# Last butterflies in the down product's tile order, and eight output and base buffers in an 8-core attention and FFN layer

### Which function is being tuned?

```python
x = layernorm(x)                                  # called xn below
out = x + attention(xn) + ffn(xn)                 # x: (2, 4096, 2048)

def ffn(input):                                   # hidden 2048, inner 8192
    x = fwht(input * SU_ug) / 64
    x_up   = x @ W_up.T   * (Wscale_ug[:8192] * 64)
    x_gate = x @ W_gate.T * (Wscale_ug[8192:] * 64)
    x = fwht(silu(x_gate) * x_up * SU_dp) / 64    # Walsh-Hadamard over 8192
    return x @ W_down.T * (Wscale_dp * 64)

def fwht(x):                                      # h = 1, 2, 4, ... n/2
    a, b = halves of each block of 2h;  a, b = a + b, a - b
```

### What was edited?

The order of j becomes `JORDER`, and the down weights are laid out in it. The loop takes up to six butterflies a round in place of four, and the last round takes none; what is left is cut into lists, one for each j in the new order, with what that j's tile of the last group needs and no more. The first eight tiles are read back five products before the end of the loop's products. The first of the steps between groups is done for four j (`EARLY`) ahead of the last tiles. Results and base have eight buffers each, the base's in memory that the loop no longer uses.

```diff
+JORDER = [0, 8, 4, 12, 2, 10, 6, 14, 1, 9, 5, 13, 3, 11, 7, 15]
 def _butterflies():
-        rounds.append(waiting[:4])
-        waiting = waiting[4:]
-    return rounds, waiting
+        if n < NG - 1:
+            rounds.append(waiting[:6])
+            waiting = waiting[6:]
+    late, taken = [], set()
+    def need(t, s):
+        if s < 0:
+            return []
+        mine = []
+        for x in waiting:
+            if t in x and x[1] - x[0] == 1 << s and x not in taken:
+                mine += need(x[0], s - 1) + need(x[1], s - 1) + [x]
+                taken.add(x)
+        return mine if mine else need(t, s - 1)
+    for j in JORDER:
+        late.append(need(48 + j, 3))
+    return rounds, late
...
-        bbuf = [snap(k) for k in range(4)]
-        obuf = [snap(k) for k in range(4, 8)]
+        bbuf = [tmp.bitcast(F32)[:, k * 512:(k + 1) * 512] for k in range(4)]
+        bbuf += [lb.bitcast(F32)[:, k * 512:(k + 1) * 512] for k in range(2)]
+        bbuf += [loraA_s.bitcast(F32)[:, k * 512:(k + 1) * 512] for k in range(2)]
+        obuf = [snap(k) for k in range(8)]
...
-            if m == 7 and q in (1, 2):
+            if m == 4 and q in (1, 2):
...
+        EARLY = [plan_pairs([(j, 16 + j)]) for j in JORDER[0:4]]
+        for k, j in enumerate(JORDER):
+            LATE.append(plan_pairs(late[k]))
+            QUAD.append(plan_pairs(([] if k < 4 else [(j, 16 + j)]) + [(32 + j, 48 + j)])
+                        + plan_pairs([(j, 32 + j), (16 + j, 48 + j)]))
+            READY.append(steps.n)
...
 # SyncE
-            sy.wait_ge(t_g, 7 * NG)
-            for j in range(16):
+            for k in range(16):
+                if k == 0:
+                    sy.wait_ge(t_g, 7 * NG - 5)
+                if k == 4:
+                    sy.wait_ge(t_g, 7 * NG)
                 for q in range(2):
...
-                if e >= 4:
-                    sy.wait_ge(v_do, e - 3)
+                if e >= 8:
+                    sy.wait_ge(d_out[tt], 16 * og)
...
-            for e in range(32):
-                og, tt = divmod(e, 8)
-                sy.wait_ge(v_do, e + 1)
-                sy.dma_start(out=out_d[...], in_=obuf[e % 4]).then_inc(d_out[e % 4], 16)
-                if e + 4 < 32:
-                    load_base(e + 4)
+            for og in range(4):
+                for tt in range(8):
+                    sy.wait_ge(v_do, 8 * og + tt + 1)
+                    sy.dma_start(out=out_d[...], in_=obuf[tt]).then_inc(d_out[tt], 16)
+                if og < 3:
+                    for tt in range(8):
+                        load_base(8 * og + 8 + tt)
...
 # VectorE
-            pairs(TAIL)
-            for j in range(16):
-                v.wait_ge(d_rl[j], 32)
-                pairs(QUAD[j][0])
-                pairs(QUAD[j][1])
+            for k in range(4):
+                v.wait_ge(d_rl[k], 32)
+                pairs(EARLY[k])
+            v.wait_ge(a_zh, 4 * NG)
+            for k in range(16):
+                if k >= 4:
+                    v.wait_ge(d_rl[k], 32)
+                pairs(LATE[k])
+                pairs(QUAD[k])
...
-                    if e >= 4:
-                        v.wait_ge(d_out[e % 4], 16 * (e // 4))
-                    v.tensor_mul(obuf[e % 4], dbank[tt], ...).then_inc(v_dm, 1)
+                        if og >= 1:
+                            v.wait_ge(d_out[tt], 16 * og)
+                        v.tensor_mul(obuf[tt], dbank[tt], ...).then_inc(v_dm, 1)
```

More of the change, by code:

```diff
@@ L172, in build_nc @@
         d_rl = [sem(f"d_rl{j}") for j in range(16)]
-        d_wsc, d_base, d_out = sem("d_wsc"), [sem(f"d_base{k}") for k in range(4)], [sem(f"d_out{k}") for k in range(4)]
+        d_wsc, d_base, d_out = sem("d_wsc"), [sem(f"d_base{k}") for k in range(8)], [sem(f"d_out{k}") for k in range(8)]
         d_w = [sem(f"d_w{k}") for k in range(4)]
@@ L309, in build_nc @@
         zplace += [xq[:, k * 1024:(k + 1) * 1024] for k in range(10)]
-        rplace = [yq[:, k * 1024:(k + 1) * 1024] for k in range(16)]
+        rplace = [yq[:, k * 1024:(k + 1) * 1024] for k in (0, 1, 2, 3, 8, 9, 10, 11, 4, 5, 6, 7, 12, 13, 14, 15)]
         rplace += [xq[:, 12288 + k * 1024: 13312 + k * 1024] for k in range(4)]
@@ L407, in item @@
             return hg, r // 4, r % 4
-        rounds, left_over = _butterflies()
+        rounds, late = _butterflies()
         at_place = {16 * q + i: 16 * (q % 2) + i for q in range(2) for i in range(16)}
@@ L453, in build_nc @@
                 first_place[t] = at_place[t]
-            PLAN.append(plan_pairs(rounds[n]))
-            if m == 7 and q in (1, 2):
+            if n < NG - 1:
+                PLAN.append(plan_pairs(rounds[n]))
+            if m == 4 and q in (1, 2):
                 for t in range(16 * (q - 1), 16 * q):
                     spilled[t] = (at_place[t], made[t])
-        TAIL = plan_pairs(left_over)
         SPILL_ORDER = sorted(spilled, key=lambda t: spilled[t][1])
-        for j in range(16):
-            at_place[j], at_place[16 + j] = 34 + 2 * j, 35 + 2 * j
+        for k, j in enumerate(JORDER):
+            at_place[j], at_place[16 + j] = 34 + 2 * k, 35 + 2 * k
             made[j] = made[16 + j] = 0
-        QUAD = []
-        for j in range(16):
-            QUAD.append((plan_pairs([(j, 16 + j), (32 + j, 48 + j)]), plan_pairs([(j, 32 + j), (16 + j, 48 + j)]), steps.n))
+        EARLY = [plan_pairs([(j, 16 + j)]) for j in JORDER[0:4]]
+        LATE, QUAD, READY = [], [], []
+        for k, j in enumerate(JORDER):
+            LATE.append(plan_pairs(late[k]))
+            QUAD.append(plan_pairs(([] if k < 4 else [(j, 16 + j)]) + [(32 + j, 48 + j)])
+                        + plan_pairs([(j, 32 + j), (16 + j, 48 + j)]))
+            READY.append(steps.n)
         ztile = dict(at_place)
@@ L512, in prog_sync @@
             sy.dma_start(out=mx.bitcast(F32), in_=wsc_d).then_inc(d_wsc, 16)
-            sy.wait_ge(t_g, 7 * NG)
             sy.wait_ge(d_sp[0], 256)
             sy.wait_ge(d_sp[1], 256)
-            for j in range(16):
+            for k in range(16):
[3 more added lines that the diff above has]
+                    sy.wait_ge(t_g, 7 * NG)
                 for q in range(2):
-                    t = 16 * q + j
-                    sy.dma_start(out=zplace[34 + 2 * j + q], in_=zscr_d[t * 128:(t + 1) * 128, :]).then_inc(d_rl[j], 16)
+                    t = 16 * q + JORDER[k]
+                    sy.dma_start(out=zplace[34 + 2 * k + q], in_=zscr_d[t * 128:(t + 1) * 128, :]).then_inc(d_rl[k], 16)
@@ L520, in prog_sync @@
             sy.wait_ge(d_bs, 512)
-            sy.wait_ge(v_g21, NG)
+            sy.wait_ge(v_z, 2 * NG)
             def load_base(e):
                 og, tt = divmod(e, 8)
-                if e >= 4:
-                    sy.wait_ge(v_do, e - 3)
-                sy.dma_start(out=bbuf[e % 4], in_=base_d[tt * 128:(tt + 1) * 128, og * 512:(og + 1) * 512]).then_inc(
-                    d_base[e % 4], 16)
-            for e in range(4):
-                load_base(e)
-            for e in range(32):
-                og, tt = divmod(e, 8)
-                sy.wait_ge(v_do, e + 1)
-                sy.dma_start(out=out_d[tt * 128:(tt + 1) * 128, og * 512:(og + 1) * 512],
-                             in_=obuf[e % 4]).then_inc(d_out[e % 4], 16)
-                if e + 4 < 32:
-                    load_base(e + 4)
@@ L539, in prog_sync @@
-            for k in range(4):
-                sy.wait_ge(d_out[k], 128)
+                if e >= 8:
+                    sy.wait_ge(d_out[tt], 16 * og)
+                sy.dma_start(out=bbuf[tt], in_=base_d[tt * 128:(tt + 1) * 128, og * 512:(og + 1) * 512]).then_inc(
+                    d_base[tt], 16)
+            for e in range(8):
+                load_base(e)
+            for og in range(4):
+                for tt in range(8):
+                    sy.wait_ge(v_do, 8 * og + tt + 1)
+                    sy.dma_start(out=out_d[tt * 128:(tt + 1) * 128, og * 512:(og + 1) * 512],
+                                 in_=obuf[tt]).then_inc(d_out[tt], 16)
+                if og < 3:
+                    for tt in range(8):
+                        load_base(8 * og + 8 + tt)
@@ L543, in prog_gpsimd @@
+            for tt in range(8):
+                sy.wait_ge(d_out[tt], 64)
         def prog_gpsimd(gp):
@@ L864, in prog_tensor @@
             for og in range(4):
-                for j in range(16):
+                for j, tile in enumerate(JORDER):
                     w = ("d", 8 * og + j // 2, 0)
@@ L869, in prog_tensor @@
                     if og == 0:
-                        t.wait_ge(v_bt, QUAD[j][2])
+                        t.wait_ge(v_bt, READY[j])
                     for tt in range(8):
@@ L882, in prog_tensor @@
                         for q in range(4):
-                            mm = t.matmul(dbank[tt], zplace[ztile[16 * q + j]][:, tt * 128:(tt + 1) * 128],
+                            mm = t.matmul(dbank[tt], zplace[ztile[16 * q + tile]][:, tt * 128:(tt + 1) * 128],
```

(26 more changed lines are left out.)

### What does the profiler show before the change?

One profiled execution on the slowest core, in us unless ns is written; L12 is line 12 of the kernel. 1 busy time (PEld: TensorE's weight loads), 2 busy tenths in 40 slices (PEclk: granted clock), 3 DMA queues, 4 the chain that ended last, 5 costly groups with the idle time before them and its releaser, 6 DMA issues.

```text
span 2205.7 us, 30820 instructions; the slowest of 8 cores (2185.3 to 2205.7 us)
## 1 busy us (share of the span) xinstructions
PE 2022.6 (92%) x10146; PEld 956.9 (43%) x10344; DVE 1085.2 (49%) x1984; ACT 724.4 (33%) x1283; POOL 96.6 (4%) x162
## 2 busy tenths in 40 slices
PE   4779799999998998999999999999995898989897
PEld 2333355455554443444444444444442343434343
DVE  6535563563654555455555666566666941010101
ACT  4453365665664440333333333333332000000000
POOL 2000000000002100000000000000000000000000
PEclk9879899999999999999999999999998999999899
DMA  9423421420325239644456545644447446464642
GB/s 243 87 73 77 96 39 21 77 37 15 65 41 163 45 61 225 140 93 78 86 96 146 94 77 115 134 79 94 77 88 177 127 76 131 77 137 77 134 77 67
DMA packets 48810, 211.81 MB, mean 96 GB/s; under 512 B 7504, under 2 KB 7888, under 8 KB 29072
## 3 DMA queue, kind: packets, MB, share of 16 engines
q0 software_dynamic: 20864, 134.75, 34.1%
q1 hardware_dynamic: 27792, 75.07, 10.7%
HBM read 315.18 MB, written 29.36 MB: 156 GB/s over the span
## 4 chain that ended last, share of the span: by engine, by line
PE 81%; DVE 6%; DMA 5%; issue 5%; ACT 2%; DVEq 0%; SPq 0%; ACTq 0%
PE sc L772 27%; PE pj L649 11%; PE sc L883 9%; PE tv L772 7%; PE pj L641 7%; PE pj L883 5%; PE tv L883 4%; DMA out<-ao 2%; PE tv L677 2%; PE tv L685 1%; PE pj L845 1%; ACT tmp L1309 1%; DMA xq<-xs 1%; DVE sc L1009 1%; PE pj L765 1%
## 5 line engine op out<-in xcount | busy, mean ns | idle before, releaser
L649 PE MATMUL pj<-hreg,war 128*128 128x512 bf16 x1273 | 298.8, 388 | 1.4 <-DMA war<-wqT 0.7
L649 PEld LDWEIGHTS pj<-hreg,war 128*128 128x128 bf16 x1280 | 125.3, 100 | 151.9 <-issue 15.1
L772 PE MATMUL sc<-yq,war 128*128 128x512 bf16 x752 | 175.0, 379 | 0.8
L1229 DVE TENSOR_TENSOR ao<-sc,mx 128x512 f32<-128x512 f32 x16 | 11.0, 687 | 333.8 <-PE sc L883 333.3
L641 PE MATMUL pj<-war,hreg 128*128 128x512 bf16 x764 | 173.0, 379 | 0.4 <-issue 0.3
L1009 DVE CUSTOM_DVE_ANT_0 sc<-sc,mx 128x640 f32<-128x640 f32 x128 | 106.6, 833 | 114.3 <-PE sc L667 114.3
L883 PE MATMUL sc<-war,hreg 128*128 128x512 bf16 x368 | 142.0, 386 | 0.9 <-issue 0.2
L1156 DVE SCALAR_TENSOR_TENSOR tmp<-sc,wu_s,ao 128x512 bf16<-128x512 f32 x96 | 71.9, 749 | 113.1 <-PE sc L772 65.7
L883 PE MATMUL sc<-war,yq 128*128 128x512 bf16 x245 | 96.1, 392 | 28.9 <-DVE hreg L1175 28.9
L772 PE MATMUL sc<-yq,mx 128*128 128x512 bf16 x501 | 120.0, 379 | 0.6
L772 PEld LDWEIGHTS sc<-yq,war 128*128 128x128 bf16 x768 | 75.2, 98 | 90.6
(11 more groups left out here) (228 smaller groups left out, 3362.4 us busy)
## 6 DMA issues: line engine op xcount, KB each, us to landing
war<-wupT POOLq DMA_DIRECT2D x32, 1024.0 KB, 7.8
war<-wgT POOLq DMA_DIRECT2D x32, 1024.0 KB, 7.7
war<-wdT POOLq DMA_DIRECT2D x32, 1024.0 KB, 7.7
hreg<-xs SPq DMA_DIRECT2D x8, 1024.0 KB, 8.3
war<-wqT POOLq DMA_DIRECT2D x8, 1024.0 KB, 8.4
war<-wkT POOLq DMA_DIRECT2D x8, 1024.0 KB, 14.7
war<-wvT POOLq DMA_DIRECT2D x8, 1024.0 KB, 7.8
ao<-base SPq DMA_DIRECT2D x32, 256.0 KB, 7.8
```

The lines of the kernel that those rows point to most:

```text
L649: t.matmul(bank, wslot(w)[:, d * 256 + (i % 2) * 128: d * 256 + (i % 2) * 128 + 128], h_at(seg, d), start=(d == 0), stop=False)
L772: mm = t.matmul(bank, left[:, d * 128:(d + 1) * 128], right[:, d * 512:(d + 1) * 512], start=(first and d == 0), stop=(d == 7), skip_group ...
```

### What were the times without the change?

| | before |
|---|---|
| three runs | 2205.62, 2207.5, 2562.61 us |
| the profiled execution's own time | 2207.49 us |
| its span, slowest core (core 0) | 2205.7 us |
| spans of cores 1 to 7 | 2193.6, 2201.0, 2185.3, 2196.9, 2188.6, 2200.5, 2203.3 us |
| granted TensorE clock, core 0 | 0.967 |
| TensorE busy | 2022.6 us, 92% |
| VectorE busy | 1085.2 us, 49% |
| share of the chain that ended last | PE 81%, DVE 6%, DMA 5%, issue 5% |
| 1720 to 1740 us, in the down product | granted clock 1.00, PE busy 19.89 us of 20 |
| 1840 to 1860 us, past the first pass's end | granted clock 0.77, PE busy 15.91 us of 20 |
| 16 matmuls of the down product in the chain | 3.45 us |

### Faster or slower?

Run time went down by 1.7%.

The changed kernel takes 2168.56 us (median of four runs, 2167.8 to 2171.71) beside 2208.02 us before: a ratio of 0.9828, interval 0.9808 to 0.9847, so 38 us or 1.7% less. Some executions (2562.61 us before is one) are disturbed and run several per cent longer; ratios leave them out, while the medians given here hold them.

The account below looks back on a forecast made before the run. TensorE was taken to bound the kernel, with waits at the start and pass ends: 2207.5 - 13.5 - 33 - 4.5 + 1 = 2157.5 us. Predicted 2157 us, 8 in 10 between 2148 and 2170 us.

Parts of the forecast that it names:

- The pass ends: At the three pass ends, eight buffers end TensorE's 23.2 us wait and the lower clock after it: about 33 us gained.
- The tail: At the kernel's end, 14.6 us from first multiplication to last addition against 9.7 us of operations: about 4.5 us gained.
- Rounds of six butterflies: In the loop, up to 2.8 us more on VectorE in some rounds, nearly all in idle time: 1 us lost.
- The start: At the down product's start, TensorE's first matmul comes at 1703.3 us in place of 1716.9 us: 13.5 us gained.
- the sum of VectorE's work: Before TensorE's first down matmul: ten butterflies at 1.39 us and a pair at some 2.5 us, 16.4 us, until 1703.3 us.
- the way to a slower kernel: Six-butterfly rounds cost 3 us each in about 15 rounds, late early reads 8 us, no clock gain: 2219.5 us.

### Why the prediction came out 11.6 us too low

**The main cause of the outcome.** The gain is the pass ends', and it comes from the buffers: with the eight result and eight base buffers alone on the old kernel the ratio is 0.9835, with the whole change it is 0.9828. Before, the multiplication that frees a PSUM bank stood behind output transfers that had to land (37.1 us of VectorE's time on core 0, the last pass included); TensorE waited 23.2 us on core 0 at three pass ends, and the granted clock was 0.77, 0.74 and 0.71 in a stretch of 20 us at each (from 1840, 1950 and 2080 us). After, it does not wait and the clock is 1.00 in the same stretches. The outputs land no sooner, in 7.9 to 8.8 us (median) at the three pass ends in place of 7.3 to 7.8 us; what changed is that nothing stands waiting for them. The rest of the change, the new order of the butterflies and the early reads, is worth 1.5 us by the two ratios, which is within their intervals.

**The pass ends, right in the mechanism, the figure partly by luck.** The forecast was 33 us, the wait of 23.2 us and the lower clock behind it, from the length of a pass (122.4 us) against its matmuls (110.4 us). Measured: 365.2 us became 331.6 us, 33.6 us. Reckoning with the length of a pass and not with the wait alone brought this term near; the wait alone would have given 23 us. But three times the 12 us between those two lengths is 36 us, and the prediction took 33 us without a reason; the three passes were not alike (122.3, 120.5 and 122.4 us).

**The tail, right.** Forecast 4.5 us, from sixteen VectorE operations without a stop behind the last pass; measured 4.05 us.

**Rounds of six butterflies, right in substance.** Doing up to six butterflies a round of the loop in place of four was forecast to lose 1 us; the first butterfly behind the loop begins at 1687.2 us in place of 1686.8 us, 0.4 us later.

**The start, wrong.** The prediction let TensorE start the down product at 1703.3 us in place of 1716.9 us, 13.5 us earlier; it started at 1715.3 us, and the first pass end came 1.2 us earlier. The step that failed is the sum of VectorE's work "from 1686.8 us on", which counted only VectorE's operations and took the tiles that four of them need, read back from memory, as already there. They were not: VectorE stood 9.55 us for them on core 0. Before, 19 butterflies lay between the loop and the first use of a tile that is read back, and covered the reads; the change cuts those to one and so makes the reads the last thing to end. The late reads were named in the prediction only as part of the way to a slower kernel, at 8 us, and had no place in the sum.

What made them late is the other transfers on the same DMA engines. With two weight transfers of 1 MB held back until the tiles had landed, and nothing else moved, VectorE did not wait at all, TensorE's wait at the start fell from 26.7 to 17.0 us on core 0, and the ratio to the kernel before was 0.9786 in place of 0.9828, 9.3 us less. With 1 MB of scales sent later instead, the wait fell to 17.0 us on four of the cores and was 23.2 to 23.8 us on the four others. The Trainium skill, in DMA: Bandwidth & Descriptors, section "Issuing engines are not separate DMA queues", says that transfers of the scalar, sync and gpsimd engines run on the same 16 DMA engines and interleave. The trace agrees: in the 10 us around VectorE's longest stop the weights' queue had 61.1% of the engines' time and the reads' queue 36.6%.

The other 2 us or so of the start are sizes. The chain ahead of the first matmul was priced at 1.39 us a butterfly, taken from butterflies whose successor used other tiles. In a chain, where each one needs the result of the one before, a butterfly takes 1.59 us: 0.79 or 0.80 us from start to start of its operations, where independent ones follow each other in 0.60 us. Five butterflies stand in such a chain, which makes 1.0 us. Another 0.8 us lies between the end of VectorE's last butterfly and TensorE's first matmul (1714.49 to 1715.30 us, and 0.8 us before as well), while the sum let TensorE start as VectorE ended; 0.4 us is the later start of the butterflies. With the tiles on time TensorE's wait is 17.0 us, and not the 15.4 us that 28.9 - 13.5 makes. The Trainium skill, in VectorE: DVE Perf Modes, section "The DRAIN you can't avoid", reports that a semaphore after each of eight copies cost nothing over one after the last. No run here leaves semaphores out; here every butterfly operation carries one, and what costs 0.19 us is a wait for the operation just ahead in place of one that was met before.

**The chances.** Over 2% faster had 76%; the measured 1.7% lies short of it by less than the 9.3 us that the late arrival of the early tiles cost. A term of 13.5 us whose condition had not been priced should have taken more of that weight away, since the gain over 2% hung on it. That 2168.56 us still lies in the stated range of 2148 to 2170 us says little for the start: that term missed by 12 us.

### What carries over to other kernels?

When a change takes work away in front of a join, look up what that work was hiding: for each transfer that the next operation needs, reckon issue time plus a landing time measured under the load of that very stretch, and see which large transfers without a deadline (weights two pieces ahead, constants for later) stand on the same engines; holding those back costs one wait. Where a profile names one of two small buffer sets as what stops a loop, the other may be just behind it: here the kernel took 2185 us with eight result and four base buffers, and 2169 us with both at eight. With four result and eight base buffers it took 2182 us beside a slower measurement of the kernel before, a ratio of 0.985 whose interval (0.9805 to 0.9896) holds that of both at eight, though TensorE waited 5.6 to 13.1 us at pass ends on five cores. Price a stop of TensorE by the length of the whole stage against its matmuls, since the clock behind the stop is part of the cost.

### What did the runs show of the hardware that was not expected?

- Two 1 MB transfers of weights by GpSimd, beside them 256 KB reads by SyncE: the reads of early tiles landed in 18.5 us (median), and in 5.9 us with the weights held back. With four result buffers, one output of 256 KB issued 0.4 us behind a weight transfer took 11.05 us, with no base read under way; other outputs were.
- The weights' queue moved 0.98 MB in 61.1% of the engines' time of 10 us, the tiles' queue 1.00 MB in 36.6%: for the same bytes landed, the weights hold the engines some 1.7 times as long. They are read as float32 and land as bf16, the tiles are bf16 in both places; whether the double bytes read are the reason was not tested.
- A VectorE operation of 128x1024 bf16 that waits for the one just ahead starts 0.79 us behind it, an independent one 0.60 us.
- After standing for 26.7 us TensorE had a granted clock of 0.50, the 1.2 GHz level, and its first eight matmuls followed each other in 0.43 us where later ones take 0.216 us: 1.7 us more for those eight.
